# Constants of a decoder block loaded and awaited in the order of the first step, pad writes on two queues

### What does this kernel compute?

```python
x = x + attn(layernorm(x), ...)        # Q, K, V; K_sample = K[:, :, k_sample_idx, :]
                                       # M = max(Q K_sample) - mean(Q K_sample); top_k(M, 34) queries
                                       # get softmax(Q K / 4) V, the others mean(V); then W_o
x = x + xattn(layernorm(x), ctx, ctx)  # relu projections, softmax(Q K / 4) V
x = x + ffn(layernorm(x), ...)         # softmax gate, top 2 of 8 experts, three layers each
```

### Which lines change?

Loads are put in another order and counted by four counters instead of one: `eye_in` (identity, column index, sample indices), `w_in` (values' and queries' weights and biases), `const_in` (the rest) and `late_in` as before. The first input rows are issued ahead of the SyncE constants. Waits for `w_in` stand in step 0 where the weights are first used; the bf16 copies of `esel` and `tri` and the masked key bias are made in step 1, and counted by `samp_ready` reaching 2. ScalarE runs one exponential of a single column ahead of step 0. The eight pad writes are split, four issued by SyncE and four by ScalarE.

```diff
--- before.py
+++ after.py
@@ -246,6 +246,14 @@
             for i in range(end, NT):
                 body(i, i % TB)
 
+        def pads_out(eng, some):
+
+            eng.wait_ge(s("t_pads"), 1)
+            for e in some:
+                row = eng.value_load(pad_i[0:1, e:e + 1], min_val=0, max_val=NE * RC - TR)
+                eng.dma_start(rows_d[bass.ds(row, TR), :].rearrange("(p s) n -> p s n", s=TS), padrow[:, :, :])\
+                    .then_inc(s("pads_out"), 16)
+
         def place(h):
 
             return h % 8 // 2, 2 * (h // 8) + h % 2
@@ -256,9 +264,13 @@
 
         @block.sync
         def _(sp):
-            for dst, src in ((ident[:, :], ident_d), (hpair[:, :], hpair_d),
-                             (esel_f, esel_d), (kcol[:, :], kcol_d), (tri_f[:, :], tri_d)):
-                sp.dma_start(dst, src).then_inc(s("const_in"), 16)
+            def first_constants():
+                for dst, src in ((ident[:, :], ident_d), (kcol[:, :], kcol_d)):
+                    sp.dma_start(dst, src).then_inc(s("eye_in"), 16)
+                with nc.allow_non_contiguous_dma(reason="small vectors, once"):
+                    sp.dma_start(bv_s[:, :], bv.rearrange("(a n) -> a n", a=1).to_broadcast([128, D])).then_inc(s("w_in"), 16)
+                for dst, src in ((hpair[:, :], hpair_d), (esel_f, esel_d), (tri_f[:, :], tri_d)):
+                    sp.dma_start(dst, src).then_inc(s("const_in"), 16)
 
             def late_constants():
 
@@ -287,7 +299,9 @@
                     alone(sp)
                     sp.dma_start(xall[:, bass.ds(u, 1), :], x[bass.ds(u, 1), :, :].rearrange("b p n -> p b n"))\
                         .then_inc(s(f"x_in{par}"), 16)
-                if is_int(u) and u == 1:
+                if u == 0:
+                    first_constants()
+                if u == 1:
                     late_constants()
 
                 t, j = u - 2, i - 1
@@ -316,11 +330,7 @@
             sp.wait_ge(s("pool_const"), 1)
             sp.dma_start(rows_d[NE * RC:NE * RC + TR, :].rearrange("(p s) n -> p s n", s=TS), padrow[:, :, :])\
                 .then_inc(s("pads_out"), 16)
-            sp.wait_ge(s("t_pads"), 1)
-            for e in range(NE):
-                row = sp.value_load(pad_i[0:1, e:e + 1], min_val=0, max_val=NE * RC - TR)
-                sp.dma_start(rows_d[bass.ds(row, TR), :].rearrange("(p s) n -> p s n", s=TS), padrow[:, :, :])\
-                    .then_inc(s("pads_out"), 16)
+            pads_out(sp, range(0, NE // 2))
             sp.wait_ge(s("t_table"), 1)
             sp.wait_ge(s("pads_out"), 16 * (NE + 1))
             sp.wait_ge(s("dispatched"), 16 * 2 * B)
@@ -341,7 +351,7 @@
             for q in range(TB):
                 sp.wait_ge(s(f"y_out{q}"), y_landed(NT - 1 - (NT - 1 - q) % TB + TB, q))
 
-        CONST, LATE = 12, 13
+        EYE, FIRST, CONST, LATE = 3, 4, 5, 13
 
 
         @block.gpsimd
@@ -378,11 +388,12 @@
                 ge(pool, f"{name}_scale", t + 1)
                 pool.tensor_tensor(rs[:, 3:4], rs[:, 2:3], rs[:, 1:2], ALU.mult).then_inc(s(f"{name}_rstd"), 1)
 
-            pool.wait_ge(s("const_in"), 16 * CONST)
 
             def step(u, i, par):
                 if is_int(u) and u == 3:
                     pool.wait_ge(s("late_in"), 16 * LATE)
+                if u == 2:
+                    pool.wait_ge(s("samp_ready"), 2)
                 tC, pC, tG = u - 3, parity(par, 3), u - 5
                 j = i - 4
                 gate = par == 0 and on2(j)
@@ -493,16 +504,16 @@
 
         @block.scalar
         def _(act):
-            for dst, src in ((wkv_s[:, :, 0:D], wk), (wkv_s[:, :, D:2 * D], wv), (wq_s[:, :, :], wq)):
-                act.dma_start(dst, src.rearrange("(c p) n -> p c n", p=128)).then_inc(s("const_in"), 16)
             with nc.allow_non_contiguous_dma(reason="small vectors, once"):
-                act.dma_start(bq_s[:, :], bq.rearrange("(c p) -> p c", p=128)).then_inc(s("const_in"), 16)
+                act.dma_start(idx_i[:, :], sidx.rearrange("(a n) -> a n", a=1).to_broadcast([128, U])).then_inc(s("eye_in"), 16)
+            for dst, src in ((wkv_s[:, :, D:2 * D], wv), (wq_s[:, :, :], wq)):
+                act.dma_start(dst, src.rearrange("(c p) n -> p c n", p=128)).then_inc(s("w_in"), 16)
+            with nc.allow_non_contiguous_dma(reason="small vectors, once"):
+                act.dma_start(bq_s[:, :], bq.rearrange("(c p) -> p c", p=128)).then_inc(s("w_in"), 16)
+                act.dma_start(wkv_s[:, :, 0:D], wk.rearrange("(c p) n -> p c n", p=128)).then_inc(s("const_in"), 16)
                 act.dma_start(bk_s[:, :], bk.rearrange("(c p) -> p c", p=128)).then_inc(s("const_in"), 16)
-                for dst, src, n in ((bv_s, bv, D), (idx_i, sidx, U)):
-                    act.dma_start(dst[:, :], src.rearrange("(a n) -> a n", a=1).to_broadcast([128, n])).then_inc(s("const_in"), 16)
-            act.wait_ge(s("const_in"), 16 * CONST)
             act.wait_ge(s("pool_const"), 1)
-            act.wait_ge(s("samp_ready"), 1)
+            act.activation(pe_[:, 0, 0:1], zero[:, :], ACT.Exp)
 
             def exp(k, t, half):
                 ge(act, f"{k}_scoresT", t + 1)
@@ -553,6 +564,8 @@
                         .then_inc(s("a_xnT"), 1)
 
                 def queries_b():
+                    if u == 0:
+                        act.wait_ge(s("w_in"), 16 * FIRST)
                     ge(act, "b_values", u + 1)
                     ge(act, "b_scoresT", u - 1)
                     for c in range(NC):
@@ -561,6 +574,8 @@
                     last.then_inc(s("b_queries"), 1)
 
                 def keys_b():
+                    if tA == 0:
+                        act.wait_ge(s("samp_ready"), 2)
                     ge(act, "a_projK", tA + 1)
                     ge(act, "b_scoresT", tA - 1)
                     for c in range(NC):
@@ -691,6 +706,9 @@
                     gate_rows()
 
             run_bodies(act, step)
+
+            act.wait_ge(s("pool_const"), 1)
+            pads_out(act, range(NE // 2, NE))
 
             def tile(i, q):
 
@@ -742,7 +760,7 @@
 
         @block.vector
         def _(dve):
-            dve.wait_ge(s("const_in"), 16 * CONST)
+            dve.wait_ge(s("eye_in"), 16 * EYE)
             dve.wait_ge(s("pool_const"), 1)
 
             dve.tensor_copy(idx_f[:, :], idx_i[:, :]).then_inc(s("idx"), 1)
@@ -758,11 +776,14 @@
             dve.reduce_sum(smax[:, 0:1], samp[:, 0:U], AX).then_inc(s("idx"), 1)
             dve.wait_ge(s("idx"), 6)
             dve.tensor_scalar(samp[:, U:UM], smax[:, 0:1], 1.0 / U, None, ALU.mult)
-            dve.tensor_copy(esel[:, :, :], esel_f)
-            for e in range(2):
-                dve.tensor_scalar(bk_e[:, :, e], bk_s[:, :], hpair[:, e:e + 1], None, ALU.mult)
-            dve.tensor_copy(ident_h[:, :], ident[:, :])
-            dve.tensor_copy(tri[:, :], tri_f[:, :]).then_inc(s("samp_ready"), 1)
+            dve.tensor_copy(ident_h[:, :], ident[:, :]).then_inc(s("samp_ready"), 1)
+
+            def other_constants():
+                dve.wait_ge(s("const_in"), 16 * CONST)
+                dve.tensor_copy(esel[:, :, :], esel_f)
+                for e in range(2):
+                    dve.tensor_scalar(bk_e[:, :, e], bk_s[:, :], hpair[:, e:e + 1], None, ALU.mult)
+                dve.tensor_copy(tri[:, :], tri_f[:, :]).then_inc(s("samp_ready"), 1)
 
             def row_max(k, t):
                 ge(dve, f"{k}_scores", t + 1)
@@ -796,6 +817,8 @@
             def step(u, i, par):
                 if is_int(u) and u == 3:
                     dve.wait_ge(s("late_in"), 16 * LATE)
+                if u == 1:
+                    other_constants()
                 tA, pA, tC, pC, tG = u - 1, parity(par, 1), u - 3, parity(par, 3), u - 5
                 j = i - 1
                 topk = par == 1 and on2(j)
@@ -871,6 +894,8 @@
                     dve.tensor_copy(slot[:, jF % 2, :, :], slot_f[:, :, :]).then_inc(s("f_slot"), 1)
 
                 def values_b():
+                    if u == 0:
+                        dve.wait_ge(s("w_in"), 16 * FIRST)
                     ge(dve, "a_vq", u + 1)
                     ge(dve, "b_pv", u - 2)
                     dve.tensor_tensor(vh["b"][:, u % 3, :, 0:DH], heads(m0[:, 0:D]), heads(bv_s[:, :]), ALU.add)\
@@ -1165,7 +1190,6 @@
                                   start=(k == 0), stop=(k == NC - 1))
                 return last
 
-            pe.wait_ge(s("const_in"), 16 * CONST)
             pe.wait_ge(s("pool_const"), 1)
             pe.wait_ge(s("samp_ready"), 1)
 
@@ -1187,6 +1211,8 @@
                     last.then_inc(s("a_turned"), 1)
 
                 def values_queries():
+                    if u == 0:
+                        pe.wait_ge(s("w_in"), 16 * FIRST)
                     ge(pe, "a_xnT", u + 1)
                     for k in range(NC):
                         mm(m0[:, 0:D], xnT[:, k, 0:L], wkv_s[:, k, D:2 * D], start=(k == 0), stop=(k == NC - 1))
@@ -1197,6 +1223,8 @@
```

(2 more changed lines are left out.)

### Where does the old version spend its time?

How to read it: one execution, slowest core, us unless ns; L and a number is a source line. 1 busy time by engine, 2 the same in 40 slices (tenths; PEclk the granted TensorE clock), 3 DMA queues, 4 the chain that set the end, 5 groups by cost and what they waited for, 6 DMA issues and landing times.

```text
span 1744.2 us, 58197 instructions
## 1 busy us (share of the span) xinstructions
PE 1623.0 (93%) x20037; PEld 1368.6 (78%) x20038; DVE 1038.2 (60%) x3060; ACT 1007.3 (58%) x2181; POOL 802.8 (46%) x1858
## 2 busy tenths in 40 slices
PE   4899999999999999999999999999765999999997
PEld 3688888888888888888888888888644888888886
DVE  2566666776667667666666776666533444444443
ACT  2576666666666666666666666666422444444443
POOL 1234444454444444444444454444332465555555
PEclk9999999999999999999999999999866999999999
DMA  2001111111111111111111111110053465655653
GB/s 82 17 21 39 35 34 33 40 48 33 33 39 36 33 39 39 42 33 39 33 36 33 39 46 35 33 39 30 20 201 115 81 104 90 92 92 91 95 87 54
DMA packets 73179, 94.25 MB, mean 54 GB/s; under 512 B 13168, under 2 KB 57456, under 8 KB 72944
## 3 DMA queue, kind: packets, MB, share of 16 engines
q0 software_dynamic: 26592, 34.18, 11.6%
q1 hardware_dynamic: 44704, 55.96, 11.1%
q10 hardware_dynamic: 1648, 0.94, 0.2%
HBM read 46.05 MB, written 46.81 MB: 53 GB/s over the span
## 4 chain that ended last, share of the span: by engine, by line
PE 74%; POOL 13%; issue 6%; DVE 4%; ACT 1%; DMA 1%; SPq 0%; POOLq 0%; ACTq 0%; DVEq 0%
PE sc L1129 7%; PE sc L1419 7%; PE sc L1438 7%; PE bank L1450 7%; POOL dispatched L439 6%; PE bank L1157 6%; PE sc L1112 6%; PE bank L1151 6%; PE bank L1164 5%; PE bank L1276 3%; PE bank L1283 3%; PE bank L1192 2%; PE bank L1203 2%; PE bank L1195 2%; PE bank L1409 2%
## 5 line engine op out<-in xcount | busy, mean ns | idle before, releaser
L770 DVE TENSOR_REDUCE xmx<-sc 128x16 f32<-128x2048 f32 x64 | 146.7, 2292 | 54.2 <-PE sc L1112 54.2
L770 DVE TENSOR_REDUCE mx<-sc 128x16 f32<-128x2048 f32 x64 | 145.7, 2276 | 37.1 <-PE sc L1112 37.0
L485 POOL DMA_INDIRECT out<-kbd,dest x72 | 112.5, 1563 | 112.0 <-DVE kbd L1086 70.6
L510 ACT ACTIVATE xprT<-sc 128x1024 f32<-128x1024 f32 x128 | 124.1, 1021 | 64.4 <-PE sc L1132 64.4
L439 POOL DMA_INDIRECT dispatched<-xrow,slot x128 | 127.7, 997 | 52.6 <-issue 50.8
L485 POOL DMA_INDIRECT out<-xkbd,dest x70 | 109.2, 1560 | 87.7 <-issue 52.3
L510 ACT ACTIVATE prT<-sc 128x1024 f32<-128x1024 f32 x128 | 124.0, 1021 | 25.6 <-PE sc L1132 25.6
L1438 PE MATMUL sc<-vh,w 128*128 128x256 f32 x568 | 134.5, 380 | 1.8 <-issue 1.3
L1450 PE MATMUL bank<-xall,xvh 128*128 x568 | 134.3, 379 | 1.0 <-issue 1.0
L425 POOL CAST xmxp<-xmx 128x16 bf16<-128x16 f32 x64 | 12.7, 198 | 246.2 <-DVE xmx L770 246.2
L1450 PEld LDWEIGHTS bank<-xall,xvh 128*128 128x128 f32 x568 | 107.8, 190 | 16.0 <-issue 1.4
(11 more groups left out here) (223 smaller groups left out, 4432.4 us busy)
## 6 DMA issues: line engine op xcount, KB each, us to landing
prT<-dispatched SPq DMA_DIRECT2D x36, 265.0 KB, 2.7
xprT<-dispatched SPq DMA_DIRECT2D x35, 265.0 KB, 2.7
xall<-in_x SPq DMA_DIRECT2D x64, 128.0 KB, 2.2
cin<-in_ctx SPq DMA_DIRECT2D x64, 128.0 KB, 2.4
out<-xall SPq DMA_DIRECT2D x64, 128.0 KB, 1.7
xall<-in_experts SPq DMA_DIRECT2D x8, 770.0 KB
dispatched<-padrow SPq DMA_DIRECT2D x9, 265.0 KB, 3.0
dispatched<-xrow,slot POOLq DMA_INDIRECT x128
```

The costliest lines, as they stand in the source:

```text
L485: pool.indirect_dma_start(out.rearrange("b p n -> (b p) n"), bass.IndirectOffsetOnAxis(ap=dest[:, q, sub:sub + 1], axis=0), y[q][:, sub, : ...
L510: act.activation(prT[k][:, 8 * half:8 * half + 8, :], sc[:, 1024 * half:1024 * half + 1024].rearrange("p (h l) -> p h l", h=H // 2), ACT.E ...
L770: dve.reduce_max(mx[k][:, :, :], sc[:, :].rearrange("p (r j l) -> p r j l", r=4, j=4), AX, negate=True)\
```

### How fast was the old version?

| what | value |
|---|---|
| time, median of 3 runs | 1742.41 us (1740.69 to 1746.54) |
| profiled execution, its own time | 1746.02 us |
| profiled execution, span | 1744.2 us, mean granted TensorE clock 0.976 |
| PE busy | 1623.0 us, 93% of the span |
| DVE, ACT, POOL busy | 60%, 58%, 46% |
| PE in 40 slices of the span | 4, 8, then 9 tenths up to slice 30; 7, 6, 5 in slices 31 to 33; then 9 to the last, a 7 |
| load of 128 KB of input rows, issue to landing | 2.2 us median |
| dispatch of rows, GpSimd, line 439 | 128 of them, 997 ns mean |
| pad write, 265 KB, issue to landing | 3.0 us median |

### What did the forecast say?

The prediction took the middle as a pipeline bound by TensorE, busy 9 tenths or more, with start and boundary outside it. From 1742.4 us it took 5.7 for the start and 3 for the boundary: 1733.7 us, range 1728 to 1739.5.

### Faster or slower?

About level: a run takes 0.32% less time than it did.

The changed kernel takes 1740.13 us (median of 8 runs, 1738.02 to 1742.31); the kernel before, run beside it and over more runs than stand above, 1745.43 us (median of 8), 3.0 us above the 1742.41 of three runs from which the forecast started. The ratio is 0.9968, 95% interval 0.9956 to 0.9980: about 5.6 us (3.5 to 7.7), where 8.7 had been forecast. The profiled execution took 1742.31 us, its span is 1740.5 us.

The account below looks back on a forecast made before the run.

Parts of the forecast that it names:

- the start: Kernel start, up to the first batches' rows: reordered loads, early exponential and moved copies were to gain 5.3 to 6 us.
- the boundary: Pad writes before the first tile load: four on each of two queues end 4.9 us sooner, counted as 3.
- its own line of 0.3%: Whole kernel: faster by over 0.3% was given 0.8, within 0.3% 0.17, slower 0.03.
- ScalarE's table load: Start, between the scale and the first normalised rows: the early exponential draws it into idle time, gaining 1.3 us.
- The copies taken out of the path ahead of the first moments: Start: casts of esel, tri and the masked bias leave the path ahead of the first moments, gaining 0.65 us.
- The same copies moved to step 1: Ahead of the second batch's moments, which the first keys wait behind: the casts come back, losing 0.85 us.
- VectorE's first cast: Start: with the three small loads landed by about 5.2 us, it runs then instead of at 10.16, gaining 4.9.
- the table of tiles and the last dispatches: Boundary: these become the limit once the pad writes end 4.9 us sooner, so only 3 us are counted.
- The rival that would have ended slower: First weights land after the first rows are turned, late constants crowd queues, dispatch holds the boundary: 1745 us; slower 0.03.
- a shift of the start moves the end one for one: Between start and boundary: TensorE is busy 9 tenths or more, so time gained at the start should reach the end.

Follow-up runs that it names:

- the start alone: The changed kernel with all eight pad writes issued by SyncE again: 1743.07 us against 1746.94 for the kernel before, ratio 0.9976.

### Why was the prediction too optimistic?

The forecast was 1733.7 us, 8.7 below the 1742.4 then known, from 5.7 at the start and 3 at the boundary. The change gives about 5.6 us (1740.13 against 1745.43, ratio 0.9968, interval 0.9956 to 0.9980). Of the 6.4 us between 1733.7 and 1740.13, 3.0 are the kernel before itself, which over eight runs took 1745.43 us and not the 1742.4 of three; the rest is gain that didn't come. The forecast was right on faster, if by little more than its own line of 0.3%, and on the start as the larger part. It was wrong on the time of the small loads at the start and on what limits the boundary. **The main cause of the gain is the earlier start: with the start alone changed the kernel took 1743.07 us against 1746.94, 4.2 us less (ratio 0.9976, 0.9964 to 0.9987). The main cause of the shortfall is the boundary, where the bytes of the writes and their landing, and not their issue, set the time: 0.56 us was gained there by the traces, and not 3.**

ScalarE's table load drawn into idle time by an early exponential, forecast at 1.3 us: right. It stood at 14.60 us on the path to the first normalised rows and stands at 3.80 now, 1.28 us long; from the end of GpSimd's last step on the scale to these rows it was 1.39 us and is 0.03. The copies taken out of the path ahead of the first moments, forecast at 0.65: from the first cast to the moments it was 2.32 us and is 1.59, 0.73 less.

The same copies moved to step 1, forecast to take back 0.85 us: right in the main. The lead falls by 0.86, from 5.50 us at the first normalised rows to 4.64 at the second; 0.73 of it is the copies, and the rest had been lost by the values, so that the last digits agree by luck.

VectorE's first cast, forecast at 5.2 us: wrong, it ran at 6.78, 3.4 us sooner than before and not 4.9. The step that failed priced the three small loads that it waits for (identity, column index, sample indices) by the median of a 128 KB load in the steady pipeline, 2.2 us. At the start the weights and rows are on their way as well, and the column index, 512 bytes, took 5.0 us to land; in the kernel before it had taken 4.4. With the column index issued first and all other loads but the first rows held back until the three had landed, it took 2.3, the identity 3.1 instead of 4.4, and the cast ran at 4.80. So the start gave 4.64 us by the traces and not 5.3 to 6; the start alone by the times gave 4.2, with an interval of 2.3 to 6.3 that holds both.

The boundary, where the eight pad writes were to be issued 4.9 us sooner from two queues: the step that failed is the one that named the table of tiles and the last dispatches as the new limit and so counted 3 us. The table was ready 4.9 us ahead of the first tile load and cost nothing, and the last of the dispatches (issued 1.3 to 1.6 us apart) landed 1.3 us ahead of the last pad. The split did bring the last issue 4.0 us forward (each queue issued every 1.5 us, where one alone had issued every 1.2), but the eight writes are 2.2 MB, and with 0.5 MB of dispatches beside them the DMA engines ran at 312 to 358 GB/s without a gap for 8 us; the last write landed 5.78 us after its issue and not 2.30. Of the 4.0 us of issues 3.5 came back as landing: from the cast of the pads' offsets to the first tile load it was 12.79 us before and 12.23 after. With the split alone the kernel took 1747.34 us, ratio 1.0002 (0.9989 to 1.0015).

Before, the engines were already 0.66 to 0.99 busy in the stretch of the pad writes, and those rows would have shown how little room there was: the 2.7 MB take 7.7 us at 350 GB/s and took 9.3, so that by the bytes about 1.6 us was the most to be gained. The bytes did end 1.4 us sooner after the cast (10.0 us instead of 11.4), but the last landing followed them by 1.4 us instead of 0.6, and only 0.56 reached the tile load; why the landing trails by more is open. With the pads cut to half their bytes the last pad again landed last, 1.1 us behind the last dispatch, and the tile load came 11.23 us after the cast, 1.0 sooner than with whole pads. The Trainium skill, "DMA: Bandwidth & Descriptors", section "Specifications", puts the limit of one core's traffic to HBM at about 358 GB/s; the stretches of the boundary agree, with 358 as the highest, while the loads of the start went above it, to 382 GB/s from 9 to 10 us of the changed kernel.

The sum of the two by the traces, 4.64 and 0.56, is 5.2 us, and the medians give 5.6. The rival that would have ended slower, weights landing behind the first turned rows, didn't come: the last of the first weights and biases landed at 7.7 us, and the first values' matmuls began at 13.19, 0.15 us after their rows were copied.

That a shift of the start moves the end one for one is borne out only within the intervals: with the start alone 4.64 us of lead gave 4.2. With the other loads held back the second rows came another 1.82 us sooner, and the time, 1741.28 us (ratio 0.9962, 0.9945 to 0.9980), doesn't show it.

TensorE's clock accounts for what single executions show between the start and the end; for the shortfall it isn't needed, and its share isn't shown. In the profiled pair the changed kernel's lead shrank from 4.64 us at the second normalised rows to 3.0 at the first score maxima and 1.6 at 1177 us. The first of these losses came as its matmuls of step 1 fell into a stretch, 24 to 28 us, whose granted clock averages 0.64, part of it at the lower level of 1.2 GHz. With extra matmuls in TensorE's gaps of the first steps the clock stayed at 1.00 in both kernels and the lead at 4.8 us up to the hundredth microsecond (4.0 at 1177); yet the two times fell alike, by about 2.4 and 2.1 us, and their distance was 5.9 us instead of 5.6, with some 4 us of uncertainty on the difference between the two. In the changed kernel TensorE had been idle from 20.1 to 22.2 us, just ahead of the first low stretch; with the extra matmuls it was busy there. The Trainium skill, "TensorE: Matmul & The Clock Gate", section "What's actually happening", says that the number of slow matmuls differs from run to run of one kernel; here the start alone and the whole change, the same program up to 1300 us, had granted clocks of 0.50 and 0.64 from 36 to 40 us.

### What carries over to other kernels?

Before the issues of transfers are split over queues, add up their bytes and those beside them and divide by the rate at which the same stretch already runs; only what the DMA engines are idle in can be gained, here 1.6 us at most and 0.56 in the event. Price a load at the start of a kernel by rows of the start: the same identity load took 4.4 us beside the others and 3.1 with them held back. Holding back what isn't needed yet brought the first rows 2.0 us further forward than reordering alone, though six runs don't show it in the time. Judge a few microseconds by medians with their intervals, and not by the lead of one pair of traces in which the clock fell differently.

### What did the hardware show that was not expected?

A load of 512 bytes took 5.0 us while about 1 MB went by in other loads, and 2.3 us when it was issued first with only the first rows, the identity and the indices beside it. The landing of the last of eight writes followed the last bytes by 0.6 us with all eight on one queue and by 1.4 with four on each of two (1.2 in the kernel with the split alone). At the boundary about 250 GB/s moved with the engines 0.8 busy when the pads were written in 528-byte pieces, and 350 when they were written in 2,120-byte pieces; the Trainium skill, "DMA: Bandwidth & Descriptors", section "Specifications", asks for 512 bytes or more for line rate, and here 528 bytes were not enough.

At the very start the record shows a granted clock of 1.00, while the first values' matmuls took 2.04 us in the changed kernel, nearly the 2.08 of the later stretch that averages 0.64 and almost twice the 1.13 of the kernel before in a stretch at 1.00, as if the engine had been at 1.2 and not at 2.4 GHz. At the start of these traces the record can't be taken for the clock.
